# A mixture-of-experts stage: ScalarE's weight rounding moved ahead of its row load, VectorE's second half of the weight remainder moved behind a remainder of the activations

## The chip, the core and the metric

The kernel runs on one core of a Trainium2 chip. The metric is the time of one execution on the device in microseconds (us); the median of several runs is compared. A separate execution, taken with the hardware profiler, gives the rows shown here.

## What is computed

The reference is a convolution-like attention followed by a mixture of experts. The part that the change touches is the second one, for 2048 tokens of 512 numbers, 32 experts and 4 experts per token:

```python
logits = x @ router_w.T                      # 2048 x 32
rw, sel = top_k(softmax(logits), 4)          # weights, normalised to sum 1
for e in range(32):
    h = silu(x @ gate_w[e].T) * (x @ up_w[e].T)      # 512 -> 192
    out += where(sel == e, rw, 0).sum(-1)[:, None] * (h @ down_w[e].T)
```

## The kernel before

An attention stage writes each token's normalised row, with its token number and its routing weights, four times to a table in HBM (`slot_rows`), once under each of its experts. The expert stage then goes over that table in tiles of 128 rows; each tile belongs to one expert. On this input there are 80 tiles for 32 experts, so an expert has two or three tiles. One pass of the stage's loop over a tile `t` is called a turn here (`routed(t, u)` on each engine, with `u = t % 4`). The loop is unrolled over four turns, `U = 4`, and buffers that are named with `u` come in rings of four.

All products are done with each factor split in two parts, a rounded one (`HI`) and the remainder (`LO`); a product is three products of parts. ScalarE rounds, VectorE forms the remainder. The steps of a tile, by engine:

- **ScalarE** (queue ACT): in turn t it first scales and stores the result of tile t-3 in SBUF (`store_y`, L881 and L882), rounds x of tile t+1 (`x_hi`, L868), then applies silu to the gate of tile t (L907). Then it issues the load of x of tile t+5 (`load_tile`, L885), which waits until VectorE has read the token numbers and weights out of the buffer of tile t+1 (`pick_tile`, semaphore `s_tile_rows`, L1263 and L1264). In a turn whose tile is the first of an expert, called a first turn here, it then rounds gate and up of the next expert in two halves (`split_gu_hi`, L808). Then it rounds the activations of tile t-1 (`hid_hi`, L874), and in a first turn the down weights of the next expert (`split_dn_hi`, L814).
- **VectorE** (DVE): `pick_tile` and the remainder of x for tile t+1 (L1253), silu times up for tile t (L1279, L1280), in a first turn the remainder of gate and up in two halves (`split_gu_lo`, L1085), the remainder of the activations of tile t-1 (`hid_lo`, L1257), in a first turn the remainder of down (L1093, L1094).
- **TensorE** (PE): in turn t the down product of tile t-3 (`down_product`, L698) with the transposes of the activations of tile t-2 (`turn_hid`, L691) in its middle, the transposes of x of tile t+1 (L661), gate and up of tile t (L671).
- **GpSimd** (POOL): `add_rows` (L522) adds the 128 result rows of a tile to the output in HBM with an indirect DMA that accumulates. At the first tile of an expert (`alone > 0`) it first waits until every earlier addition has landed, since two experts can add to the same row of the output.
- **SyncE** (SP) loads an expert's weights (1.15 MB) two experts ahead, when the slot's last reader, `split_dn_lo`, is through.

The coupling of POOL with the rest is in these lines. POOL, ahead of the first addition of an expert and ahead of each one:

```python
pool.wait_ge(s_yt, t + 1)
...
for place in range(U):
    done = (t - u) * (16 // U) + (16 if place < u else 0)
    ...
        pool.wait_ge(s_y_out[place], done)
```

and ScalarE, in `store_y`, since the result buffers `yt` are a ring of four:

```python
act.wait_ge(s_y_out[u], (t - u) * (16 // U))
```

The order of the work on each engine is the order of the code; each engine runs its queue in that order.

Of the kernel before, what the change touches and what calls it, by code (L numbers as in the profile page):

```python
# [27 lines left out]
P = 128  # L28
# [19 lines left out]
E_BITS = 5  # L48
# [9 lines left out]
ROWS = REGIONS * REGION  # L58
RING = 2
# [12 lines left out]
U = 1 << U_BITS  # L72
# [3 lines left out]
GU_HALVES = [slice(n * NL * GU // 2, (n + 1) * NL * GU // 2) for n in range(2)]  # L76
# [3 lines left out]
def build(nc, x, ctx_t, taps, skip_d, router_t, weights, down_rest, out):  # L80
    ctx = ExitStack()
    with ctx:
# [168 lines left out]
        s_tile_rows = sem("s_tile_rows")  # L251
# [484 lines left out]
        def _(act):  # L736
# [147 lines left out]
            def load_tile(t, u, start):  # L884
                act.dma_start(xt[u][:, :], slot_rows[bass.ds(start, P), :]).then_inc(s_xt[u], 16)  # L885
# [12 lines left out]
            def routed(t, u):  # L898
                if not early(t, LAG):
                    store_y(t - LAG, (u - LAG) % U)  # L900
                x_hi(t + 1, (u + 1) % U)
                word = act.value_load(act_tab[:, bass.ds(t, 1)], min_val=0, max_val=E * ROWS - 1)  # L902
                following = word & (E - 1)
                act.wait_ge(s_gu, t + 1)
                if not early(t, 2):
                    act.wait_ge(s_hid, t - 1)
                nc.scalar.activation(gate[u % 2][:, :], bank[2 + u % 2][:, 0:INTER], ACT.Silu).then_inc(s_gate, 1)  # L907
                act.wait_ge(s_tile_rows, t + 2)
                load_tile(t + 1 + U, (u + 1) % U, (word >> E_BITS).with_bounds(min_val=0, max_val=ROWS - P))


                with act.If(following > 0):
                    split_gu_hi(following, following % RING)
                if not early(t, 1):
                    hid_hi(t - 1, (u - 1) % U)
                with act.If(following > 0):
                    if not early(t, 2):
                        act.wait_ge(s_y, t - 1)
                    split_dn_hi(following, following % DN_RING)
# [12 lines left out]
        def _(dve):  # L932
# [145 lines left out]
                dve.wait_ge(s_row_f, i + 1)  # L1078
                v.tensor_copy(row_u[m][:, :], row_f[:, :]).then_inc(s_rows, 1)

            def split_gu_lo(e, slot):

                for n, half in enumerate(GU_HALVES):
                    dve.wait_ge(s_gu_hi, e * len(GU_HALVES) + (n + 1))
                    ins = v.tensor_tensor(one(w_gu[LO], slot)[:, half], one(raw, e % RING)[:, half],  # L1085
                                          one(w_gu[HI], slot)[:, half].bitcast(F32), ALU.subtract)
                ins.then_inc(s_gu_lo, 1)

            def split_dn_lo(e, slot):

# [181 lines left out]
            def routed(t, u):  # L1272
                pick_tile(t + 1, (u + 1) % U)
                x_lo(t + 1, (u + 1) % U)
                following = dve.value_load(tile_tab[:, 1, bass.ds(t, 1)], min_val=0, max_val=E - 1)  # L1275
                dve.wait_ge(s_gate, t + 1)
                if not early(t, 2):
                    dve.wait_ge(s_hid_t, t - 1)
                v.tensor_tensor(hid[u % 2][:, 0:INTER], gate[u % 2][:, :], bank[2 + u % 2][:, INTER:GU], ALU.mult)  # L1279
                v.tensor_tensor(hid[u % 2][:, INTER:], gate[u % 2][:, P:], bank[2 + u % 2][:, INTER + P:GU], ALU.mult).then_inc(s_hid, 1)  # L1280
                with dve.If(following > 0):
                    split_gu_lo(following, following % RING)
                if not early(t, 1):
                    hid_lo(t - 1, (u - 1) % U)
                with dve.If(following > 0):
                    split_dn_lo(following, following % DN_RING)
            over_routed(dve, routed)
            last_turn = dve.value_load(count_tab[:, :], min_val=MIN_TILES - U, max_val=MAX_TILES - U)
# [40 lines left out]
```

## Time and profile before

| | |
|---|---|
| median of 3 runs (lowest to highest) | 621.7 us (620.61 to 626.81) |
| the profiled execution's own time | 615.57 us |
| its span, first to last instruction | 613.8 us |
| mean granted TensorE clock | 0.958 |
| expert stage in the trace | from about 258 us to the end |

In the rows that follow the start of an instruction is counted from the start of the span. In a timeline row the bracket at the end is the idle time of the engine just before the instruction, and what ended it; "issue" there means nothing that the profile shows. A releaser is inferred: where the engine that is named had long been done, it was another.

### The profile page before, as it was taken

The page shows a single profiled execution, that of the slowest core. Times are in us where ns is not written, and L with a number is a line of the kernel's source. Part 1 is how long each engine was busy: PE and PEld are TensorE (multiplying, and loading weights), DVE is VectorE, ACT ScalarE, POOL GpSimd, SP SyncE. Part 2 cuts the span into 40 slices and gives each one's busy share as a digit, 9 for nine tenths or more (in the row PEclk, how much of TensorE's full clock was granted, in tenths as well). Part 3 has the DMA queues.
Part 4 walks back from the last instruction along what each step waited for, and adds up shares of the span by engine and source line. Part 5 has one row for each costly group of instructions (what it writes and reads, how often), then busy time and mean ns, then how long its engine had stood idle before and what let it go on. Part 6 is the DMA issues. An engine that isn't in the chain of part 4 may idle for free.

```text
span 613.8 us, 15144 instructions
## 1 busy us (share of the span) xinstructions
PE 543.0 (88%) x2882; PEld 456.6 (74%) x2883; DVE 462.4 (75%) x1294; ACT 388.9 (63%) x852; POOL 290.5 (47%) x343
## 2 busy tenths in 40 slices
PE   3899999999999963489999999999999999999970
PEld 2677777777777743388888888888888988978850
DVE  1999999999999974558677777667776677767630
ACT  4367777777776565057767767666677667666640
POOL 7245776777777636112424335243535335243433
PEclk9999999999999975599999999999999999999995
DMA  6468896776677324468899999998988889879765
GB/s 203 122 219 303 279 296 232 256 225 222 218 231 255 137 106 159 146 219 225 220 227 289 257 233 253 229 266 212 291 208 251 226 221 277 202 216 266 130 108 66
DMA packets 55364, 133.50 MB, mean 217 GB/s; under 512 B 6368, under 2 KB 10592, under 8 KB 51232
## 3 DMA queue, kind: packets, MB, share of 16 engines
q1 hardware_dynamic: 26448, 71.84, 35.2%
q0 software_dynamic: 16640, 38.28, 29.0%
q10 hardware_dynamic: 12240, 22.98, 12.2%
q8 instruction: 12, 0.20, 0.1%
q14 instruction: 24, 0.20, 0.1%
HBM read 79.75 MB, written 53.33 MB: 217 GB/s over the span
## 4 chain that ended last, share of the span: by engine, by line
PE 30%; issue 8%; DVE 6%; ACTq 5%; ACT 5%; DVEq 3%; DMA 2%; POOLq 0%; POOL 0%
PE Y L671 15%; PE bank L698 10%; PE Y L661 3%; DVE w_gu L1085 3%; ACT w_gu L808 3%; ACTq L885 2%; PE bank L691 2%; DVEq L1275 1%; DMA out<-kv,row_now 1%; ACT kv L882 1%; ACTq L902 1%; ACTq L814 1%; DVE hidT L1257 1%; DVEq L1085 0%; DMA kv<-slot_rows 0%
## 5 line engine op out<-in xcount | busy, mean ns | idle before, releaser
L522 POOL DMA_INDIRECT out<-kv,row_now x80 | 129.1, 1613 | 228.0 <-DMA out<-kv,row_now 132.0
L671 PE MATMUL Y<-w_gu,xtT 128*128 x960 | 188.6, 345 | 2.9 <-DVE w_gu L1085 1.2
L559 PE MATMUL Y<-kv,toep 128*128 128x288 f32 x640 | 170.0, 417 | 9.0 <-DVE terms L986 7.4
L671 PEld LDWEIGHTS Y<-w_gu,xtT 128*128 128x128 f32 x960 | 164.5, 190 | 6.3 <-issue 5.5
L559 PEld LDWEIGHTS Y<-kv,toep 128*128 128x128 f32 x640 | 118.3, 192 | 48.9 <-DVE terms L986 11.1
L698 PE MATMUL bank<-w_dn,hidT 128*128 x400 | 126.4, 418 | 10.8 <-issue 4.7
L466 POOL TENSOR_TENSOR kv<-ctx_sb 128x256 f32<-128x256 f32 x128 | 75.5, 618 | 46.0 <-DVE attnT L1012 42.5
L487 POOL DMA_INDIRECT slot_rows<-xn,row_u x64 | 66.2, 1035 | 39.3 <-issue 14.9
L698 PEld LDWEIGHTS bank<-w_dn,hidT 128*128 128x128 f32 x400 | 66.5, 188 | 23.5 <-issue 18.0
L1085 DVE TENSOR_TENSOR w_gu<-raw,w_gu (+1 forms) x64 | 58.5, 955 | 28.7 <-ACT w_gu L808 28.5
L1253 DVE TENSOR_TENSOR xtT<-Y,xtT 128x512 fp32r<-128x512 f32 x81 | 55.8, 689 | 29.7 <-ACT xtT L868 29.7
L874 ACT ACTIVATE hidT<-bank 128x256 fp32r<-128x256 f32 x80 | 30.1, 377 | 64.0 <-DVE picked L1264 50.9
L808 ACT ACTIVATE w_gu<-raw (+1 forms) x64 | 50.6, 838 | 20.9 <-issue 15.7
L868 ACT ACTIVATE xtT<-Y 128x512 fp32r<-128x512 f32 x81 | 47.8, 591 | 16.5 <-PE Y L661 16.5
L882 ACT ACTIVATE kv<-bank,tile_weight 128x512 f32<-128x512 f32 x80 | 54.6, 682 | 0.2 <-issue 0.2
L661 PE MATMUL Y<-ident,kv 128*128 128x128 f32 x324 | 49.5, 276 | 5.6 <-DMA kv<-slot_rows 5.6
L661 PEld LDWEIGHTS Y<-ident,kv 128*128 128x128 f32 x324 | 40.7, 142 | 16.6 <-issue 5.4
L1257 DVE TENSOR_TENSOR hidT<-bank,hidT 128x256 fp32r<-128x256 f32 x80 | 33.7, 421 | 16.4 <-ACT hidT L874 16.3
L973 DVE TENSOR_TENSOR terms<-Y,qT 128x512 f32<-128x512 f32 x64 | 43.7, 683 | 0.3 <-issue 0.3
L1279 DVE TENSOR_TENSOR hid<-gate,Y 128x192 f32<-128x192 f32 x80 | 28.1, 351 | 15.8 <-ACT gate L907 9.3
L995 DVE TENSOR_TENSOR terms<-terms 128x1024 f32<-128x1024 f32 x32 | 39.7, 1239 | 0.1
L907 ACT ACTIVATE gate<-Y 128x192 f32<-128x192 f32 x80 | 26.6, 333 | 15.3 <-PE Y L671 15.2
(137 smaller groups left out, 691.7 us busy)
## 6 DMA issues: line engine op xcount, KB each, us to landing
raw<-weights SPq DMA_DIRECT2D x32, 1024.0 KB, 5.9
kv<-slot_rows ACTq DMA_DIRECT2D x85, 264.0 KB, 6.1
toep<-taps_d SPq DMA_DIRECT2D x32, 256.0 KB, 4.2
slot_rows<-pad_rows SPq DMA_DIRECT2D x8, 792.0 KB, 5.1
ctx_sb<-ctx_t SPq DMA_DIRECT2D x32, 192.0 KB, 4.0
out<-xr SPq DMA_DIRECT2D x16, 256.0 KB, 5.0
raw<-down_rest SPq DMA_DIRECT2D x32, 128.0 KB, 6.8
slot_rows<-pad_rows SPq DMA_DIRECT2D x6, 528.0 KB, 5.2
```

The lines of the kernel that those rows point to most:

```text
L466: g.tensor_tensor(kv[n][:, c, 0:HALF * HC].rearrange("p (d b i) -> p d b i", d=HALF, b=B), base, shifted, ALU.mult)
L487: g.indirect_dma_start(out=slot_rows[:, :], out_offset=bass.IndirectOffsetOnAxis(ap=row_u[m][:, k:k + 1], axis=0), in_=xn2[:, m, :], in_of ...
L522: g.indirect_dma_start(out=out[:, :], out_offset=bass.IndirectOffsetOnAxis(ap=row_now[u][:, 0:1], axis=0), in_=yt[u][:, :], in_offset=None ...
L559: mm = nc.tensor.matmul(Y[:, lo, 0:NPAIR], toep[par * HPT + hp][:, (lo - m) * P:(lo - m + 1) * P], kv[par * HPT + hp][:, m, :], start=(m = ...
L661: mm = nc.tensor.transpose(bank[u % 2][:, c * P:(c + 1) * P], xt[u][:, c * P:(c + 1) * P], ident[:, :])
L671: return nc.tensor.matmul(o, xtT[u % 2][x_part][:, c * P:(c + 1) * P], w_gu[w_part][:, bass.ds(slot, 1), c * GU:(c + 1) * GU].rearrange("p ...
L698: return nc.tensor.matmul(bank[6 + u % 2][:, :], hidT[u % 2][h_part][:, c * P:(c + 1) * P], w_dn[w_part][:, bass.ds(slot, 1), c * L:(c + 1 ...
L808: nc.scalar.activation(one(w_gu[HI], slot)[:, half], one(raw, e % RING)[:, half], ACT.Copy).then_inc(s_gu_hi, 1)
L868: nc.scalar.activation(xtT[u % 2][HI][:, :], bank[u % 2][:, :], ACT.Copy).then_inc(s_xt_hi, 1)
L882: nc.scalar.activation(yt[u][:, :], bank[6 + u % 2][:, :], ACT.Copy, scale=tile_weight[:, bass.ds(t, 1)]).then_inc(s_yt, 1)
L1085: ins = v.tensor_tensor(one(w_gu[LO], slot)[:, half], one(raw, e % RING)[:, half], one(w_gu[HI], slot)[:, half].bitcast(F32), ALU.subtract)
L1253: v.tensor_tensor(xtT[u % 2][LO][:, :], bank[u % 2][:, :], xtT[u % 2][HI][:, :].bitcast(F32), ALU.subtract).then_inc(s_xt_lo, 1)
```

## The change

Three moves, all inside the loop over tiles:

1. On ScalarE `load_tile` with its wait for `s_tile_rows` moves from directly behind silu to behind `hid_hi`. So in a first turn the rounding of gate and up stands directly behind silu, and in every other turn `hid_hi` does.
2. On VectorE, in a first turn, the second half of `split_gu_lo` moves from in front of `hid_lo` to behind it.
3. `split_gu_lo` takes the halves as an argument for that; it signals after the second half as before.

```diff
@@ ScalarE, routed(t, u)
                 nc.scalar.activation(gate[u % 2][:, :], bank[2 + u % 2][:, 0:INTER], ACT.Silu).then_inc(s_gate, 1)
-                act.wait_ge(s_tile_rows, t + 2)
-                load_tile(t + 1 + U, (u + 1) % U, (word >> E_BITS).with_bounds(min_val=0, max_val=ROWS - P))
-
-
                 with act.If(following > 0):
                     split_gu_hi(following, following % RING)
                 if not early(t, 1):
                     hid_hi(t - 1, (u - 1) % U)
+                act.wait_ge(s_tile_rows, t + 2)
+                load_tile(t + 1 + U, (u + 1) % U, (word >> E_BITS).with_bounds(min_val=0, max_val=ROWS - P))
                 with act.If(following > 0):
@@ VectorE
-            def split_gu_lo(e, slot):
-
-                for n, half in enumerate(GU_HALVES):
+            def split_gu_lo(e, slot, halves_of_it=(0, 1)):
+
+                for n in halves_of_it:
+                    half = GU_HALVES[n]
                     dve.wait_ge(s_gu_hi, e * len(GU_HALVES) + (n + 1))
...
-                ins.then_inc(s_gu_lo, 1)
+                if n == 1:
+                    ins.then_inc(s_gu_lo, 1)
@@ VectorE, routed(t, u)
                 with dve.If(following > 0):
-                    split_gu_lo(following, following % RING)
+                    split_gu_lo(following, following % RING, (0,))
                 if not early(t, 1):
                     hid_lo(t - 1, (u - 1) % U)
                 with dve.If(following > 0):
+                    split_gu_lo(following, following % RING, (1,))
                     split_dn_lo(following, following % DN_RING)
```

ScalarE's queue in a first turn, from silu on, before. The rows ISA, REGISTER_ALU and COMPARE_AND_BRANCH are register and wait instructions of the queue; `kv<-slot_rows` is the load of x.

```order
L907 ACTIVATE gate<-Y 128x192 [waits s_hid,s_gu]
L885 ISA [waits s_tile_rows]
L885 DMA kv<-slot_rows 128x528
L912 REGISTER_ALU
L912 COMPARE_AND_BRANCH
L805 REGISTER_ALU
L808 ISA [waits s_raw_ready]
L808 REGISTER_ALU
L808 ACTIVATE w_gu<-raw 128x768
```

The same place of ScalarE's queue in the changed kernel, whose lines 908 and on are those of 912 and on before, down to the next branch:

```order
L808 ACTIVATE w_gu<-raw 128x768
L908 UNCONDITIONAL_BRANCH
L874 ACTIVATE hidT<-bank 128x256 [waits s_hid_t]
L885 ISA [waits s_tile_rows]
L885 DMA kv<-slot_rows 128x528
L914 COMPARE_AND_BRANCH
```

The load and its wait have gone from between silu and the first half of the rounding to between `hid_hi` and the branch around the rounding of down.

VectorE's queue in a first turn, from the second half of the remainder of gate and up, before:

```order
L1085 TENSOR_TENSOR w_gu<-raw,w_gu 128x768
L1281 UNCONDITIONAL_BRANCH
L1257 TENSOR_TENSOR hidT<-bank,hidT 128x256 [waits s_hid_hi]
L1285 COMPARE_AND_BRANCH
L1091 REGISTER_ALU
L1093 ISA [waits s_dn_hi]
```

and in the changed kernel, from the first half (its line 1084 is line 1085 before):

```order
L1084 TENSOR_TENSOR w_gu<-raw,w_gu 128x768
L1281 UNCONDITIONAL_BRANCH
L1257 TENSOR_TENSOR hidT<-bank,hidT 128x256 [waits s_hid_hi]
L1285 COMPARE_AND_BRANCH
L1083 ISA
L1084 ISA [waits s_gu_hi]
L1084 ISA
L1084 TENSOR_TENSOR w_gu<-raw,w_gu 128x768
L1091 REGISTER_ALU
L1093 ISA [waits s_dn_hi]
```

`hid_lo` now stands between the two halves; the number of its instructions and of its branches is the same.

## Rows read from the trace of the kernel before

**Rows 1.** The stretch 300 to 580 us by engine: length, busy time (instructions), clock, DMA

```profile
300.00:580.00 280.00, 270.56 (x1542) 240.13 (x1541) 204.12 (x582) 190.27 (x417) 110.28 (x68) 1.00 0.91 237
```

**Rows 2.** Waits from 265 to 610 us: total us, times, longest us

```profile
POOL out L522 <- DMA out<-kv,row_now: 132.0, 23, 6.9
POOL out L522 <- issue: 61.5, 46, 25.3
POOL out L522 <- ACT kv L882: 34.5, 11, 6.8
...
ACT hidT L874 <- DVE picked L1264: 50.9, 30, 2.3
```

**Rows 3.** POOL's timeline, additions of tiles 17 to 19, of 67, and the last

```profile
350.43 2.07 POOL L522 DMA_INDIRECT out<-kv,row_now  x1 [6.18 <-DMA out<-kv,row_now]
352.80 1.56 POOL L522 DMA_INDIRECT out<-kv,row_now  x1 [0.30 <-issue]
360.29 1.73 POOL L522 DMA_INDIRECT out<-kv,row_now  x1 [5.93 <-DMA out<-kv,row_now]
...
553.01 1.56 POOL L522 DMA_INDIRECT out<-kv,row_now  x1 [1.40 <-issue]
...
603.05 1.56 POOL L522 DMA_INDIRECT out<-kv,row_now  x1 [0.30 <-issue]
```

**Rows 4.** The additions from issue to landing: the one at 352.80 us

```profile
DMA to landing us min/median/max: 6.6/6.6/6.6
```

**Rows 5.** The same over the whole expert stage, all 80

```profile
DMA to landing us min/median/max: 4.8/6.8/9.4
```

**Rows 6.** ScalarE's timeline, first turn 19, turn 20, start of first turn 21

```profile
339.81 0.33 ACT L907 ACTIVATE gate<-Y 128x192 f32<-128x192 f32 x1
340.69 1.58 ACT L808 ACTIVATE w_gu<-raw  x2 [0.54 <-issue]
...
343.48 0.68 ACT L882 ACTIVATE kv<-bank,tile_weight 128x512 f32<-128x512 f32 x1
...
344.52 0.34 ACT L907 ACTIVATE gate<-Y 128x192 f32<-128x192 f32 x1
345.84 0.34 ACTq L885 DMA_DIRECT2D kv<-slot_rows  x1
346.53 0.39 ACT L874 ACTIVATE hidT<-bank 128x256 fp32r<-128x256 f32 x1 [1.67 <-DVE picked L1264]
346.90 0.20 ACT L881 ACTIVATE row_now<-tile_rows 128x1 uint32 x1
...
348.07 0.33 ACT L907 ACTIVATE gate<-Y 128x192 f32<-128x192 f32 x1
```

**Rows 7.** VectorE's timeline, end of the reading of tile 21's weights

```profile
345.56 0.08 DVE L1264 DVE_READ_ACCUMULATOR picked<-kv,tile_ids  x1
```

**Rows 8.** Loads of x from 262 to 590 us, issue to landing

```profile
DMA to landing us min/median/max: 2.7/6.2/8.9
```

**Rows 9.** POOL's timeline, additions of tiles 1 to 3

```profile
280.08 1.59 POOL L522 DMA_INDIRECT out<-kv,row_now  x1 [5.63 <-issue]
283.23 1.56 POOL L522 DMA_INDIRECT out<-kv,row_now  x1 [1.56 <-issue]
290.88 1.56 POOL L522 DMA_INDIRECT out<-kv,row_now  x1 [6.09 <-DMA out<-kv,row_now]
```

**Rows 10.** ScalarE's timeline, turns 0 to 4: splits, and results of tiles 1 and 2

```profile
262.20 0.33 ACT L907 ACTIVATE gate<-Y 128x192 f32<-128x192 f32 x1 [3.33 <-PE Y L671]
...
263.30 1.58 ACT L808 ACTIVATE w_gu<-raw  x2 [0.77 <-issue]
...
274.79 1.58 ACT L808 ACTIVATE w_gu<-raw  x2 [0.74 <-SPq L350]
...
277.58 0.68 ACT L882 ACTIVATE kv<-bank,tile_weight 128x512 f32<-128x512 f32 x1
...
281.03 0.67 ACT L882 ACTIVATE kv<-bank,tile_weight 128x512 f32<-128x512 f32 x1
```

**Rows 11.** TensorE's timeline, gate and up of tile 2

```profile
266.56 1.67 PE L671 MATMUL Y<-w_gu,xtT 128*128 x8 [1.23 <-DVE w_gu L1085]
```

**Rows 12.** ScalarE's timeline, the result of tile 67

```profile
550.72 0.69 ACT L882 ACTIVATE kv<-bank,tile_weight 128x512 f32<-128x512 f32 x1
```

## The prediction

> **What bounds the kernel now.** I read the busy time of the expert stage first, then the waits, then the timelines of the engines that wait. TensorE looks like the bound: it is busy 270.56 of 280 us [rows 1]. But the waits show who is never ahead. POOL's additions to the output account for nearly all of its idle time, and most of that is the wait of one addition for the landing of others [rows 2]. In POOL's timeline the pattern repeats from tile 3 to the end [rows 3]. An expert's first addition (350.43, 360.29) stands behind 5.9 to 6.2 us of idle time; the next ones of the expert follow with 0.30 us idle. Of the 80 additions 31 stand behind more than 4 us (tiles 3, 5, 8 and so on to 76: every first tile of an expert but the very first), 41 behind 0.30 to 0.33. What ends the long wait is the landing: the addition at 352.80 took 6.6 us to land [rows 4], so until 359.4, and the next expert's first one starts 0.9 us later. It isn't the result. Tile 17's was written by ScalarE at 343.48 to 344.16 [rows 6], over 6 us ahead of its addition at 350.43. (The waits view puts 34.5 us of these gaps down to ScalarE; there too the result had been written long before.)
>
> So POOL has a chain of its own: an expert takes (tiles - 1) x 1.86 us (1.56 and 0.30), one landing and 0.9 us. Results that come earlier do not shorten it. It runs from 283.23 [rows 9] to the last addition at 603.05 [rows 3] and the end behind it, in 31 links of one landing each.
>
> TensorE and ScalarE run at nearly the same pace, 280 us for 68 tiles or 4.12 us each [rows 1], since the ring of four result buffers holds them back where they get too far ahead and their own waits do the rest. Their own chain is ScalarE's. From one first turn's silu to the next, 339.81 to 348.07 [rows 6], it needs 8.26 us for two tiles, where TensorE's busy time is 270.56 / 68 = 3.98 per tile, or 7.96.
>
> **The change part by part.** In a first turn the rounding of gate and up starts 0.88 us (340.69 - 339.81) or 1.10 us (263.30 - 262.20) behind the start of silu, with ScalarE idle for 0.54 to 0.77 of it [rows 6, 10]. The queue issues the load there, 0.34 us and its address registers. Taken away, the rounding starts between 0.34 us (the issue alone) and 0.54 us (the idle time in the shorter case) sooner; I take 0.5, since the registers go along. Behind `hid_hi` the load is issued while ScalarE still has the second half of the rounding (0.8 us) and `hid_hi` to do, so it costs nothing; without that cover it would cost the same 0.5 and the gain would be gone.
>
> In the turn behind a first turn ScalarE now waits 1.67 us in front of `hid_hi` for VectorE's reading of the next weights [rows 6], which ends at 345.64 [rows 7]. 30 such waits sum to 50.9 us [rows 2]. In the changed order `hid_hi` fills this idle time, but the wait stays: the load, `store_y` and everything behind them still stand behind it. What goes is the 0.37 us between the starts of `hid_hi` and `store_y` (346.53 to 346.90). VectorE's work is the same in sum; `hid_lo` comes one half (about 0.9 us) sooner, the second half of gate and up about 0.4 us later relative to the first, which nobody waits for at that point: the expert's first product is two turns away.
>
> So ScalarE's chain gets some 0.9 us shorter per expert (0.5 and 0.37), over 31 experts up to 27 us, more than TensorE has to give. Whether any of it reaches the end is decided by POOL's chain, and there only two places take it.
>
> The start: POOL waits for results until tile 2. The additions of tiles 1 and 2 follow their results (done at 278.26 and 281.70) by 1.8 and 1.5 us [rows 9, 10]; from tile 3 on the landings rule. Tile 2's result comes earlier by 0.5 us through turn 0, whose rounding TensorE waits for (1.23 us at 266.56 [rows 11]), by 0.5 us through the rounding of turn 3 at 274.79 ahead of tile 1's result, by 0.37 in turn 4, and a little by `hid_hi` in turn 1. That is 1.4; I take 1.5. The bounds are 0 (the load finds no cover) and 2.2.
>
> Tile 67: its addition stands behind 1.40 us instead of 0.30 [rows 3] because its result ends at 551.41 [rows 12], 1.6 us ahead of the issue, the same distance as at tile 2. With ScalarE ahead by more than a microsecond by then, this 1.1 us goes. The other short irregularities (three of 0.8) have no result to wait for.
>
> The sum is -1.5 - 1.1 = -2.6 us against the profiled execution: 615.57 becomes 613.0. The median of the runs lies 6.1 us above that execution; the difference carried over gives 621.7 - 2.6 = 619.1.
>
> What stays unknown is the landing. It varies from 4.8 to 9.4 us around 6.8 [rows 5], the DMA engines are busy 0.91 of the time [rows 1], and the weight loads will move against the additions, since ScalarE and VectorE run ahead until the ring stops them. A change of the mean by 0.1 us is 3.1 us over 31 links. The trace gives no sign for it; I take 0, with 0.25 either way, or 7.8 us.
>
> The loads of x are issued later in every turn, by 1 to 2 us. They land in 6.2 us, 8.9 at most [rows 8], and are wanted four turns later, 4 x 4.12 = 16.5 us, so nothing waits for them. The Trainium skill (DMA: Bandwidth & Descriptors, Rules for kernel authors) says to issue a DMA early, compute, and wait late; that rule speaks against this move, and had the loads no slack its price would be an estimated 1.5 us x 80 = 120 us, by the rows it is nothing.
>
> **The rivals.** *ScalarE's chain is the bound after all.* For it: its 8.26 against 7.96 per pair, and results that reach POOL only 1.6 us ahead in places. Then TensorE's idle time goes: 280 - 270.56 = 9.44 us in 68 tiles, 11 us in 80, and 610.7. Against it: POOL's 31 links would have to shrink together by 8.4 us, 0.27 each.
>
> *The additions land later* (the other side). ScalarE and VectorE, no longer late, hand back a weight slot sooner, and the 1.15 MB load falls fully on the last addition of an expert. The place is the landing that ends each link, the price 31 us per microsecond of mean landing. It passes the gain from 0.08 us on, and a mean of 0.4 us more gives 12.4 - 2.6 = +9.8, or 631.5. Against it: the weight loads already overlap additions in most links. The Trainium skill (DMA: Bandwidth & Descriptors, Queues, rings and completion order) says that each DMA engine goes round between the queues that have work, a packet at a time; by that rule a landing lengthens with what the other queues hold at the moment, and the spread of 4.8 to 9.4 us agrees with it.
>
> *The load finds no cover.* ScalarE's queue stops at the semaphore of `hid_hi` or of the load long enough that the rounding of down starts late; the 0.5 us is paid in the same turn again. Then the start gains nothing, and 621.7 stays.
>
> **How the numbers follow.** The forecast has a chance of 0.70, ScalarE's chain 0.13, later landings 0.08, no cover 0.09. One per cent, 6.2 us, is about what a measurement of this kernel can tell from no change. The forecast's own range by the landing is 619.1 - 7.8 to 619.1 + 7.8, 611.3 to 626.9. It holds most of no cover; to reach the first rival's 610.7 with its spread the low end goes to 609, and the high end stays at 626.5. Faster by over 1% (under 615.5) needs the first rival or landings 0.12 us shorter: 0.13 and 0.2 x 0.70, 0.27. Slower by over 1% (over 627.9) needs landings 0.28 us longer: 0.09. The rest is 0.64.
>
> **What would show it.** In the changed kernel's profile the rounding of gate and up starts about 0.35 to 0.6 us behind silu; the wait that the profile now puts in front of `hid_hi` stands in front of `store_y`, with fewer microseconds; the addition of tile 2 starts near 281.7 and that of tile 67 has 0.3 us in front; and POOL still has 31 long gaps, while ScalarE's waits for the ring (landing of an addition) grow. If POOL's long gaps shrink in sum by more than 8 us, or a good part of them ends with a result instead of a landing, the forecast's mechanism is wrong; if the rounding starts no sooner, the first step is.

## Result

The changed kernel is slower.

| | before | after |
|---|---|---|
| median of the runs, us | 621.15 (614.87 to 626.81) | 634.42 (633.14 to 645.31) |
| ratio, 95% interval | | 1.028 (1.021 to 1.035) |
| span of the profiled execution, us | 613.8 | 633.2 |

Medians in this document can contain runs that the machine disturbed; the ratios leave those out, and where too few others are left no ratio is given and the lowest time stands beside the median.

In the profile after, TensorE has less to do in the same stretch, 256.08 us in place of 270.56 [rows 1], and the DMA engines too, 0.85 in place of 0.91. The columns are those of [rows 1]. TensorE's mean granted clock in the stretch was 0.96 in place of 1.00, so it ran at the lower of its two levels, 1.2 and 2.4 GHz, for a small part of it. It stood idle for 23.9 of the 280 us, and what ended the links was not its work but the landings, as the rows below show.

```profile
300.00:580.00 280.00, 256.08 (x1429) 230.42 (x1428) 185.71 (x537) 178.08 (x385) 102.38 (x63) 0.96 0.85 224
```

The waits from 265 to 630 us (columns as in [rows 2]) show the two things that the change did to ScalarE: its wait for VectorE's reading no longer stands in front of the activations (`hidT`, 50.9 us before) but in front of `store_y` (`row_now`, 17.1 us), and there it now waits 43.9 us for landings of additions, since its ring of four results is full.

```profile
POOL out L522 <- DMA out<-kv,row_now: 121.2, 20, 10.0
...
POOL out L522 <- ACT kv L882: 45.5, 9, 8.3
ACT row_now L881 <- DMA out<-kv,row_now: 43.9, 12, 8.4
...
ACT row_now L881 <- DVE picked L1264: 17.1, 13, 2.0
```

POOL's timeline after. The first two rows answer to [rows 9], the row at 574.84 and the last to [rows 3]. In between stand a last addition of an expert (323.83), the next expert's two (333.69, 335.84) and the first of the one after that; then the longest gap of the stage.

```profile
282.88 1.56 POOL L522 DMA_INDIRECT out<-kv,row_now  x1 [1.25 <-issue]
290.20 1.56 POOL L522 DMA_INDIRECT out<-kv,row_now  x1 [5.76 <-DMA out<-kv,row_now]
...
323.83 1.56 POOL L522 DMA_INDIRECT out<-kv,row_now  x1 [0.30 <-issue]
333.69 1.85 POOL L522 DMA_INDIRECT out<-kv,row_now  x1 [8.30 <-ACT kv L882]
335.84 1.57 POOL L522 DMA_INDIRECT out<-kv,row_now  x1 [0.30 <-issue]
345.26 1.56 POOL L522 DMA_INDIRECT out<-kv,row_now  x1 [7.85 <-issue]
...
409.92 2.22 POOL L522 DMA_INDIRECT out<-kv,row_now  x1 [0.30 <-issue]
422.10 2.29 POOL L522 DMA_INDIRECT out<-kv,row_now  x1 [9.96 <-DMA out<-kv,row_now]
...
574.84 1.56 POOL L522 DMA_INDIRECT out<-kv,row_now  x1 [0.31 <-issue]
...
622.89 1.56 POOL L522 DMA_INDIRECT out<-kv,row_now  x1 [0.30 <-issue]
```

Two of these brackets do not name the landing: the one at 333.69 names ScalarE and the one at 345.26 `issue`. The result added at 333.69 had been written by 324.94, though, and by their records the additions at 323.83 and 335.84 landed after 9.04 and 8.56 us, 0.82 and 0.86 us ahead of these starts. In all 31 links, before and after, the result had been written 4.2 us or more ahead of the expert's first addition.

The last addition starts at 622.89 in place of 603.05, 19.84 us later. Taking for each expert the time from the issue of its last addition to its landing, the 31 links sum to 220.2 us in place of 200.4: 19.8 more, 7.10 us in the mean in place of 6.46. That is the whole loss. From a landing to the next expert's first addition the 31 links take 28.5 us in sum in both executions, so nothing else grew there. The landings of all additions together did not get longer; their median over the stage is 6.1 us (6.8 before [rows 5]):

```profile
DMA to landing us min/median/max: 4.4/6.1/11.3
```

So only some landings are long, and these end links. The addition at 409.92 is the longest: 422.10 less it, less the 0.92 us from a landing to the next start, is 11.3. The row of the two additions of the next expert, at 333.69 and 335.84:

```profile
DMA to landing us min/median/max: 8.6/8.6/8.7
```

What is beside them is seen in SyncE's queue, which hands out the weight loads. After:

```profile
287.39 0.34 SPq L344 DMA_DIRECT2D raw<-weights  x1
...
326.35 0.34 SPq L344 DMA_DIRECT2D raw<-weights  x1
...
334.98 0.34 SPq L344 DMA_DIRECT2D raw<-weights  x1
...
412.23 0.34 SPq L344 DMA_DIRECT2D raw<-weights  x1
```

Before, the loads of the same experts as the first two:

```profile
287.78 0.34 SPq L344 DMA_DIRECT2D raw<-weights  x1
...
328.78 0.34 SPq L344 DMA_DIRECT2D raw<-weights  x1
```

and POOL's row of the last addition that answers to the one at 323.83, with the next expert's first:

```profile
325.06 1.56 POOL L522 DMA_INDIRECT out<-kv,row_now  x1 [0.30 <-issue]
332.49 1.56 POOL L522 DMA_INDIRECT out<-kv,row_now  x1 [5.87 <-DMA out<-kv,row_now]
```

Before, the load at 328.78 begins 3.72 us behind the addition at 325.06, and the next expert follows after 5.87 us of idle time. After, the load at 326.35 begins 2.52 us behind the addition at 323.83, and the idle time is 8.30. The load at 334.98 begins 0.86 us ahead of the addition at 335.84 (7.85), the one at 412.23 begins 2.31 us behind the last addition of its expert at 409.92 (9.96, a landing of 11.3 us). Over four experts, from the first to the second row of SyncE, the loads take 38.96 us in place of 41.00, so 0.5 us less for an expert, while POOL's additions gain less than half of that: from [rows 9] to the rows above, 283.23 to 325.06 is 41.83 us before, 282.88 to 323.83 is 40.95 after. The loads catch up with the additions that they had followed at a distance.

### The profile page after: what moved, and what is told of

Read it like the earlier page. It is cut to its first block and busy times, and to the rows that moved or that the text cites. A ratio compares the mean times of both kernels' runs of the same rounds, so it can differ in the third digit from the quotient of the medians.

```text
span 633.2 us, 15144 instructions
## 1 busy us (share of the span) xinstructions
PE 547.9 (87%) x2882; PEld 464.8 (73%) x2883; DVE 459.3 (73%) x1294; ACT 391.4 (62%) x852; POOL 291.5 (46%) x343
## 5 line engine op out<-in xcount | busy, mean ns | idle before, releaser
L671 PE MATMUL Y<-w_gu,xtT 128*128 x960 | 194.8, 353 | 23.5 <-ACT xtT L868 17.1
L671 PEld LDWEIGHTS Y<-w_gu,xtT 128*128 128x128 f32 x960 | 170.1, 196 | 27.4 <-issue 26.6
L698 PEld LDWEIGHTS bank<-w_dn,hidT 128*128 128x128 f32 x400 | 68.9, 193 | 12.9 <-issue 9.4
L881 ACT ACTIVATE row_now<-tile_rows 128x1 uint32 (+1 forms) x80 | 15.9, 199 | 93.5 <-DMA out<-kv,row_now 43.9
L1084 DVE TENSOR_TENSOR w_gu<-raw,w_gu (+1 forms) x64 | 61.1, 957 | 16.8 <-ACT w_gu L808 16.2
```

The source lines that it names most:

```text
L671: return nc.tensor.matmul(o, xtT[u % 2][x_part][:, c * P:(c + 1) * P], w_gu[w_part][:, bass.ds(slot, 1), c * GU:(c + 1) * GU].rearrange("p ...
L698: return nc.tensor.matmul(bank[6 + u % 2][:, :], hidT[u % 2][h_part][:, c * P:(c + 1) * P], w_dn[w_part][:, bass.ds(slot, 1), c * L:(c + 1 ...
```

## The experiments

The theories, in the order in which they came up. **Theory 1**: the weight loads now run beside the last addition of an expert and stretch its landing. **Theory 2**: ScalarE's new wait for landings in its ring is the cause. **Theory 3**: VectorE's part is. **Theory 4**, theory 1 made sharper after the first four runs: what counts is when a load begins, and ScalarE's chain and POOL's were nearly as long as each other. **Theory 5**: the overlap counts, not the start. **Theory 6**: the size of the load's rows makes the stretch. **Theory 7**: the new order of ScalarE is harmful by itself. Landings given below are those of the experts' last additions, mean over 31 links, taken from the records of issues and landings; a link's landing is also seen in POOL's timeline, as the next expert's first start less the last one's start less 0.92 us, as long as POOL itself is not late.

### Which part

Each engine's move alone, the other engine as before.

> ScalarE's move alone (split of gate and up, then hid_hi, then the load of x), VectorE as before. Theory 1 (weight loads now begin beside the last addition of an expert and stretch its landing): ScalarE's part alone lets the split and with it the weight load come earlier, so most of the loss is here, 628 to 636 us, with landings of the experts' last additions of 6.9 us or more in the mean. Theory 3 (VectorE's second half behind the low part of hid delays what hands out the weights): without VectorE's part the time is that of before, 619 to 623 us.

Measured: 639.3 us in the median, 626.7 at the lowest, against 616.7 for the kernel before on that chip. No ratio could be formed; the lowest time lies just under the 628 to 636 of theory 1.

> VectorE's split of the low part alone, ScalarE as before. Theory 1: VectorE has the low part of hid some tenths sooner and the weight load some tenths later, and no load begins within 3 us of a last addition as long as ScalarE's order is the old one: 617 to 624 us. Theory 3: the loss is VectorE's, 628 to 636 us.

Measured: ratio 0.997 (0.990 to 1.005); landings 6.33 us. VectorE's part costs nothing, theory 3 falls, and so ScalarE's is what moves the time. That rests on this elimination, as ScalarE's run gave no ratio.

### Without the bytes of the loads

Both kernels here leave out most of each weight load from the third expert on, so their results are not the reference's.

```diff
-load_expert(n * RING + slot, slot)
+load_part(n * RING + slot, slot)   # raw[:, slot, 0:P] and raw[0:REST, slot, WHOLE:WHOLE + P] alone
```

> The kernel after the change with each weight load from the third expert on cut to 128 of its 2,048 columns and 128 of those of the rest (all other weights stay those of the first two experts, so the results are not the reference's). Theory 1: with no weight load in flight each last addition lands in 4.8 to 5.8 us, as the undisturbed ones do now, in place of 7.10 in the mean: 31 links by 1.3 to 2.3 us, 40 to 70 us less, 565 to 595 us, and equal to the kernel before with the same cut within 1%. Theory 2 (ScalarE now waits for landings in its ring of four ahead of the loads of x and of the split, and that wait makes the additions late): the cut helps, but the kernel after stays some 10 us or more above the kernel before with the same cut.

Measured: 603.1 us, ratio to the kernel before 0.980 (0.971 to 0.989); landings 5.27 us.

> The kernel before the change with the same cut of the weight loads (the results are not the reference's). Theory 1: 31 links by 0.7 to 1.7 us less (6.46 us in the mean falls to 4.8 to 5.8), 570 to 600 us, the same as the kernel after with the cut within 1%. Theory 2: 10 us or more below the kernel after with the cut.

Measured: 617.1 us, ratio 1.003 (0.999 to 1.007); landings 4.87 us. Without the bytes the long landings are gone in both. But theories 1 and 2 both miss: the kernel before gains nothing from landings 1.6 us shorter, and the changed kernel is then 14 us faster than it. POOL's timeline of the kernel before with small loads shows why:

```profile
340.77 1.56 POOL L526 DMA_INDIRECT out<-kv,row_now  x1 [4.13 <-DMA out<-kv,row_now]
343.43 1.56 POOL L526 DMA_INDIRECT out<-kv,row_now  x1 [1.10 <-issue]
348.96 1.56 POOL L526 DMA_INDIRECT out<-kv,row_now  x1 [3.97 <-DMA out<-kv,row_now]
351.67 1.56 POOL L526 DMA_INDIRECT out<-kv,row_now  x1 [1.16 <-issue]
```

The second addition of an expert no longer follows after 0.30 us. It stands behind 1.10 or 1.16, because of its result. ScalarE writes that one from 341.13 to 341.81:

```profile
341.13 0.68 ACT L886 ACTIVATE kv<-bank,tile_weight 128x512 f32<-128x512 f32 x1
```

that is 1.62 us ahead of the addition at 343.43, the distance that marks a wait for a result in [rows 9, 10]. Of the 46 additions from tile 4 on that are not an expert's first, 5 follow at once in this kernel and 41 in the kernel before with full loads. ScalarE's chain of the old order is then the bound. In the changed kernel with small loads ScalarE is ahead again here, and 24 of the 46 follow at once:

```profile
345.77 1.56 POOL L526 DMA_INDIRECT out<-kv,row_now  x1 [4.30 <-ACT kv L886]
347.63 1.56 POOL L526 DMA_INDIRECT out<-kv,row_now  x1 [0.30 <-issue]
353.59 1.56 POOL L526 DMA_INDIRECT out<-kv,row_now  x1 [4.40 <-ACT kv L886]
```

An expert of two tiles takes 7.82 us here (353.59 - 345.77) and 8.19 there (348.96 - 340.77). So the change does shorten ScalarE's chain, by at least 14 / 31 = 0.45 us per expert. At least, because the changed kernel with small loads has TensorE busy for 275.18 of the 280 us, so that TensorE is nearly the limit there (columns of [rows 1]):

```profile
300.00:580.00 280.00, 275.18 (x1602) 249.45 (x1600) 205.16 (x601) 196.69 (x430) 114.73 (x70) 1.00 0.72 143
```

With full loads the chain of the old order was about as long as POOL's, since the kernel before takes the same time with either, and it set the distance between loads and additions.

### Where the load begins

The first pair binds the load to an addition. At the last one of the expert four before, on the kernel before:

```diff
+ends = pool.value_load(tile_tab[:, 3, bass.ds(t + 1, 1)], min_val=0, max_val=1)   # POOL, behind the issue
+with pool.If(ends > 0):
+    pool.sem_inc(s_last, 1)
...
+pool.sem_inc(s_last, 2)                                                          # POOL, once, ahead of the loop
...
+sp.wait_ge(s_last, (n - 1) * RING + (slot + 1))                                  # SyncE
 load_expert(n * RING + slot, slot)
```

> The kernel before the change, with one wait more on SyncE: each weight load from the third in the expert stage on begins when POOL has issued the last addition of the expert four before it (POOL signals it behind the issue). Theory 4: what lengthens a landing is a load of 1,024 KB that begins in the stretch from 1 us ahead of a last addition's issue to 2.8 us behind it (in the kernel after, 8.0 to 11.3 us for most of these; in the kernel before no load begins there). Here nearly all do: 25 or so links at 8 to 10 us in place of 6.5, 40 to 90 us more, 655 to 705 us. Theory 5: where in the expert the load begins doesn't matter, as each last addition shares the queues with some load anyway: 612 to 630 us.

Measured: 711.4 us, ratio 1.156 (1.144 to 1.169); landings 8.76 us, 21 of 31 over 8 us. Nothing in ScalarE's or VectorE's order differs from the kernel before. A pair of rows of POOL's timeline, and SyncE's row between them:

```profile
389.23 1.56 POOL L524 DMA_INDIRECT out<-kv,row_now  x1 [0.30 <-issue]
398.86 1.56 POOL L524 DMA_INDIRECT out<-kv,row_now  x1 [8.07 <-DMA out<-kv,row_now]
```

```profile
389.51 0.34 SPq L345 DMA_DIRECT2D raw<-weights  x1
```

A load 0.28 us behind the addition leaves 8.07 us of idle time. Theory 5 falls. The 31 landings are 71 us longer in sum than before. The time exceeds the range expected because additions other than an expert's first also started 2.58 us apart in the mean, 2.11 before, some 23 us in all: POOL now reads a table value behind every issue (idle times of about 0.6 us in place of 0.30 in most of them), and some results came late.

At the first addition of the expert four before, on the kernel after (`s_first` counted by POOL ahead of that issue, the same wait on SyncE):

> The kernel after the change, with one wait more on SyncE: a weight load begins no sooner than the first addition of the expert four before it is issued, which is 1.9 us ahead of the last addition of an expert of two tiles and 3.7 us ahead for three. Theory 4: no load begins in the harmful stretch, the landings of last additions come back to 6 to 7 us, and the time to 605 to 622 us. Theory 5: the overlap is as before it, and the time stays at 628 to 640 us.

Measured: 630.4 us, ratio 1.025 (1.016 to 1.034); landings 6.82 us, none over 8.0. The long landings are gone as theory 4 says, but most of the short ones of 5 to 6 us went with them: each load, begun about half a microsecond ahead of an expert's first addition, is still running when the last one is issued. The mean counts (a sum of 211.5 us in place of 200.4), and the expectation of 605 to 622 missed it.

The next six runs let SyncE keep the distance by itself. POOL signals once an expert, and SyncE counts steps before it looks for the earlier load:

```diff
+sp.wait_ge(s_first, (n - 1) * RING + (slot + 1))
+for _ in range(90):                     # 70, 90, 120, 140
+    sp.sem_inc(s_pause, 1)
 landed((slot - 1) % RING, n if slot else n - 1)
```

> The kernel after the change, the load bound in time again, but by SyncE itself: POOL signals only once an expert, ahead of its first addition, and SyncE then counts 90 steps (78 ns each on POOL in the run before, so some 7 us) before it looks for the earlier load's landing and hands out the next. A load so begins 2.9 us or more behind the last addition of the expert five before, and POOL pays one step an expert in place of a table load for every addition. Theory 4: landings of last additions as in the run with POOL's steps, 5.5 to 6.0 us in the mean (7.10 in the kernel after), none over 8.2; the additions' chain is then shorter than ScalarE's, and the time that of the kernel after with small loads and a little, 602 to 614 us, faster than the kernel before. Theory 7: 628 to 640 us.

Measured: 630.0 us, ratio 1.016 (1.004 to 1.028); landings 6.93 us. This execution holds the comparison within itself, since the count came out shorter than meant and experts of three tiles got their load too soon. POOL's timeline:

```profile
409.09 1.56 POOL L527 DMA_INDIRECT out<-kv,row_now  x1 [0.30 <-issue]
419.73 1.78 POOL L527 DMA_INDIRECT out<-kv,row_now  x1 [9.08 <-issue]
421.81 1.56 POOL L527 DMA_INDIRECT out<-kv,row_now  x1 [0.30 <-issue]
428.14 1.56 POOL L527 DMA_INDIRECT out<-kv,row_now  x1 [4.77 <-DMA out<-kv,row_now]
...
443.59 1.56 POOL L527 DMA_INDIRECT out<-kv,row_now  x1 [0.30 <-issue]
455.04 2.06 POOL L527 DMA_INDIRECT out<-kv,row_now  x1 [9.89 <-DMA out<-kv,row_now]
```

and SyncE's loads:

```profile
410.27 0.34 SPq L345 DMA_DIRECT2D raw<-weights  x1
...
424.82 0.34 SPq L345 DMA_DIRECT2D raw<-weights  x1
...
444.61 0.34 SPq L345 DMA_DIRECT2D raw<-weights  x1
```

A load 1.18 us behind the last addition (410.27 - 409.09): 9.08 us idle. One 3.01 us behind (424.82 - 421.81): 4.77. One 1.02 us behind: 9.89. The eight links with a load from 1 us ahead to 2.5 us behind land in 9.56 us in the mean, the other 22 in 5.99.

> The kernel before the change with the same count on SyncE. Theory 4: its landings shorten to 5.5 to 6.2 us, and ScalarE's chain of the old order ends last, as with small loads: 614 to 622 us, no faster than the kernel before, and 5 to 14 us slower than the kernel after with the same count. Theory 7: faster than the kernel after with the count.

Measured: 621.9 us, ratio 0.994 (0.977 to 1.012); landings 6.35 us. It was not 5 to 14 us slower than the kernel after with the same count but rather faster (0.994 against 1.016, with intervals that overlap), the order that theory 7 gives. With 90 steps the loads of that kernel still met eight last additions and here only one, so this pair does not part theories 4 and 7; the pair with 120 steps does.

> The kernel after the change with 70 steps on SyncE, some 1.6 us sooner: 3.1 us or more behind the last addition for an expert of two tiles, but only 1.3 us for one of three, inside the harmful stretch. Theory 4: experts of three tiles have landings of 8 to 10 us where ScalarE's releases don't come later by themselves, and the time lies between those of the kernel after and of 90 steps, 608 to 630 us. If the start of a load doesn't matter: the same as with 90 steps.

Measured: 655.4 us, ratio 1.046 (1.025 to 1.067): slower than the range expected, and slower than with 90 steps as the start of the load demands: 23 of the 30 links had a load in that stretch.

> The kernel after the change with 120 steps on SyncE. A step took 65 ns and not 78, so that 90 steps put the loads at 2.5 us and more behind the last addition of an expert of two tiles (landings of 5.1 to 6.2 us) but at 1.0 to 2.2 us for three (8.3 to 10.7 us). 30 steps more move both by 1.95 us: to about 4.5 and 3.0 us. Theory 4: no landing of a last addition over 8 us, 5.5 to 6.2 us in the mean, and the time at 602 to 616 us, below the kernel before. Theory 7 (the new order of ScalarE is harmful by itself): 625 us or more.

Measured: 613.7 us, ratio 0.996 (0.992 to 1.000); all twelve runs lie from 610.1 to 617.9. Landings 6.43 us, above the 5.5 to 6.2 expected, one of them, 8.1, over 8. **The change costs nothing once the loads keep their distance**, and theory 7 falls. This is the lowest median of the complete versions: some 20 us below the kernel after, whose order of ScalarE and VectorE it has unchanged, and the same as the kernel before within 1%. POOL's timeline around the same experts:

```profile
405.70 1.56 POOL L527 DMA_INDIRECT out<-kv,row_now  x1 [0.30 <-issue]
412.59 1.56 POOL L527 DMA_INDIRECT out<-kv,row_now  x1 [5.33 <-ACT kv L888]
414.45 1.59 POOL L527 DMA_INDIRECT out<-kv,row_now  x1 [0.30 <-issue]
421.75 1.56 POOL L527 DMA_INDIRECT out<-kv,row_now  x1 [5.71 <-DMA out<-kv,row_now]
```

```profile
408.27 0.34 SPq L345 DMA_DIRECT2D raw<-weights  x1
...
419.43 0.34 SPq L345 DMA_DIRECT2D raw<-weights  x1
```

The loads begin 2.57 and 4.98 us behind the last additions, and the idle times are 5.33 and 5.71.

> The kernel before the change with 120 steps on SyncE. Theory 4: landings of 5.8 to 6.4 us, ScalarE's chain of the old order as long as before: 612 to 622 us, the same as the kernel before within 1% and 3 to 12 us slower than the kernel after with 120 steps. Theory 7: faster than that kernel.

Measured: 617.0 us, ratio 0.998 (0.994 to 1.002), all twelve runs from 614.7 to 618.8; landings 6.37 us. With loads held alike the changed order is 3.4 us faster in the median, at the low edge of the 3 to 12 expected. The landings of the changed kernel stayed at 6.43 us, where small loads had given 5.27, so that POOL's chain still hides most of the 14 us. A load that begins 5 us behind one last addition may end beside the next; no run tests that.

> The kernel after the change with 140 steps on SyncE, 1.3 us later than with 120: loads at 4.3 us or more behind every last addition, but their ends come 1.3 us later too, beside the next expert's last addition. Theory 4: landings of 5.8 to 6.8 us, none over 8.2, 606 to 622 us. Theory 7: 625 us or more.

Measured: 619.4 us, ratio 1.006 (1.002 to 1.010); landings 6.55 us, one of them, 9.0, over the 8.2 expected at most. As expected, a little worse than 120.

An earlier form of the bound let POOL count (a table load behind every addition, and 56 steps behind an expert's last):

> The kernel after the change, where a weight load begins no sooner than about 3.5 us behind the issue of the last addition of the expert five before it (POOL counts 56 small semaphore steps, 43 ns each by its rows, while it waits for landings anyway, and then signals SyncE). Theory 4: this keeps the loads out of the stretch in which a landing ends only with the load (begun 1 us ahead to 2.5 us behind the issue), and leaves them where the kernel before has them (2.9 us behind and later): no landing of a last addition over 8 us, 6.0 to 6.6 us in the mean, 608 to 622 us. Rival, theory 7 (the loss is in the new order of ScalarE itself, such as the later loads of x, and the long landings only go with it): 628 to 640 us.

Measured: 643.2 us, ratio 1.041 (1.030 to 1.052); landings 5.56 us.

> The kernel before the change with the same bound on its weight loads. Theory 4: hardly any load of it begins sooner, so the landings and the time stay as they are: 608 to 622 us, within 1% of the kernel before. It tells what the bound itself costs (the steps of POOL and the signal).

Measured: 646.2 us, ratio 1.047 (1.038 to 1.057); landings 5.72 us. The bound itself cost the kernel before some 26 us, which neither expectation had: POOL's steps took 78 ns each, not 43, so that 56 of them are 4.4 us, and its table load stands between additions, 0.67 us in place of 0.30. From a landing to the next expert's first addition now pass 1.78 us in the mean in the kernel after and 1.70 in the kernel before, 0.92 in either without the bound. So POOL's own count ends most of the links in both kernels, and that no loss is left between the two does not speak for theory 4 against 7.

```profile
345.93 1.56 POOL L524 DMA_INDIRECT out<-kv,row_now  x1 [5.41 <-ACT kv L890]
348.16 1.56 POOL L524 DMA_INDIRECT out<-kv,row_now  x1 [0.67 <-issue]
```

### Two that told less

The load in four DMAs of 2 KB rows:

```diff
-sp.dma_start(raw[:, slot, 0:WHOLE], ...)
+for part in range(4):
+    columns = slice(part * WHOLE // 4, (part + 1) * WHOLE // 4)
+    sp.dma_start(raw[:, slot, columns], ...)
```

> The kernel after the change, with the 1,024 KB of a weight load in four DMAs of 512 columns each, so that a packet is 2 KB (0.09 us each by the SyncE queue's rows of that size) and not 8 KB (0.31 us). The same bytes at the same point. Theory 6, the mechanism inside theory 4: a DMA engine takes the packets of the queues in turn, so that each of the 16 packets of an addition (8 rows read and written on each engine) waits for one packet of the load: 16 times 0.31 is 5.0 us on top of 4.8, and 16 times 0.09 is 1.4. The last additions land in 5.5 to 6.5 us, and the time goes to that of ScalarE's chain, 600 to 614 us, below the kernel before. If only the bytes in flight count, the landings stay at 7 us and the time at 628 to 640 us.

Measured: 639.0 us, ratio 1.036 (1.026 to 1.045).

> The kernel before the change with the same four DMAs of 2 KB rows. Theory 6: the landings of last additions fall from 6.46 to 5.3 to 6.2 us, but ScalarE's chain then ends last, as in the run with small loads (617 us): 612 to 620 us, and so slower than the kernel after with the same DMAs by 5 to 14 us. If only the bytes count: unchanged, 611 to 622 us, and faster than the kernel after with them.

Measured: 638.9 us in the median, 621.9 at the lowest, no ratio. Theory 6 falls: with smaller rows the changed kernel gets neither to the 600 to 614 us expected nor below the one before.

ScalarE slowed, with the same rounding of the down weights in four pieces:

```diff
-nc.scalar.activation(one(w_dn[HI], slot), one(raw, e % RING)[:, NL * GU:], ACT.Copy).then_inc(s_dn_hi, 1)
+for part in range(4):
+    first, end = part * 2 * L // 4, (part + 1) * 2 * L // 4
+    ins = nc.scalar.activation(one(w_dn[HI], slot)[:, first:end], ...)
+ins.then_inc(s_dn_hi, 1)
```

> The kernel after the change with ScalarE's rounding of the down weights in four instructions of 256 columns (379 ns each by the row of that size, 1.5 us) in place of one of 1,024 (1.05 us): the same work, 0.46 us more of ScalarE per expert, as much as the change gave it by the two runs with small loads (14 us over 31 experts). Theory 4: ScalarE no longer gets ahead of the additions, the loads stay out of the harmful stretch for longer, and the kernel is faster than the kernel after in spite of the added time: 612 to 626 us. Theory 7: ScalarE is later still, 632 to 645 us.

Measured: ratio 1.013 (0.998 to 1.028), 634.3 us in the median, 623.5 at the lowest. It lies between theories 4 and 7 and tells them apart only weakly, in favour of 4: more work for ScalarE did not make the kernel slower than the kernel after, 1.028.

### The links of the executions together

Counting the 30 links from the second on by whether a weight load began from 1 us ahead of the last addition's issue to 2.5 us behind it (starts from SyncE's and POOL's rows, landings from their records):

```
kernel                      load in that stretch   others        sum of 31 landings
before                       0                     30: 6.45 us   200.4
after                        7: 9.17 us            23: 6.50      220.2
before, load at last        27: 9.19                3: 5.27      271.6
VectorE's part alone         1: 6.88               29: 6.32      196.2
after, load at first         0                     30: 6.83      211.5
after, 70 steps             23: 8.31                7: 6.12      240.4
after, 90 steps              8: 9.56               22: 5.99      214.8
before, 90 steps             1: 6.15               29: 6.35      196.7
after, 120 steps             0                     30: 6.43      199.3
before, 120 steps            0                     30: 6.38      197.4
after, 140 steps             0                     30: 6.46      202.9
```

In the kernel after, seven such links at 2.67 us more are 18.7 of its 19.8 us. The stretch was drawn from the first traces, and its edge is not sharp: with 70 steps four loads that began 1.9 to 2.1 us behind met landings of 4.9 to 5.7 us, the only such load of two other kernels in the table, 2.37 us behind, one of 6.2 and one of 6.9, and from 2.5 to 2.8 us behind landings from 5.0 to 9.0 occur.

## Why the prediction was wrong

**POOL's chain as the bound: right, but it was not alone.** The time moved by what the 31 landings moved, 19.8 of 19.84 us, and results that come earlier did not shorten it. But "Their own chain is ScalarE's" stood beside it as a chain with room, and the run with small loads showed it to be about as long as POOL's: shorter landings gave the kernel before nothing. The pages of the profile point the same way: of the chain that ended last, `DMA out<-kv,row_now` made 1% of the span before and 13% after, TensorE's instructions 30% and 17%.

**The rounding 0.5 us sooner, `hid_hi` out of the wait: right.** The start behind silu is 0.52 us (336.73 to 337.25) in place of 0.88, with 0.19 us idle; the mean over the first turns is 0.47 in place of 1.00. The wait stands in front of `store_y`. ScalarE's chain got shorter by at least 0.45 us per expert by the two runs with small loads, half of the 0.9 that were summed up; more could not show there.

```profile
335.37 0.20 ACT L881 ACTIVATE row_now<-tile_rows 128x1 uint32 x1 [1.25 <-DVE picked L1264]
...
336.73 0.33 ACT L907 ACTIVATE gate<-Y 128x192 f32<-128x192 f32 x1
337.25 1.58 ACT L808 ACTIVATE w_gu<-raw  x2 [0.19 <-issue]
```

**The start, -1.5 us: right within the stage, hidden in the total.** Silu of turn 0 began at 263.48 in this execution, 1.28 us later than in [rows 10], before any moved instruction had run; the result of tile 2 began at 280.68, 0.35 sooner than there. The turns gave 1.63 us, and the addition of tile 2 came 0.35 us sooner.

**Tile 67, -1.1 us: right there, and lost elsewhere.** Its addition stands behind 0.31 us in place of 1.40. But from tile 3 on the steps within experts take 91.2 us in sum, 90.9 before, so the chain did not gain it.

**The loads of x later, no cost: right.** The run with 120 steps has them in the new place and is not slower than the kernel before.

**The landing, "I take 0, with 0.25 either way": this is the step that failed.** It measured +0.64 us in the mean of the 31 links, 19.8 us. The rival of later landings, given a chance of 0.08, came true, at 0.64 in place of the 0.4 that gave its 631.5. "The trace gives no sign for it" was wrong: the trace of before had the sign in two views that were not laid side by side, the starts of the weight loads and of the last additions. No load there begins nearer than 2.9 us behind one or 3.6 us ahead of one. With that distance next to a term that makes ScalarE and VectorE, who release the loads, faster by some tenths per expert, the direction could have been read: the loads reach the additions within four experts. What was said against that rival, that the loads already overlap additions in most links, is true and beside the point: by the table above what counts is when, seen from the addition's issue, the load begins. (For the high end of its range the prediction has 626.9 by its sum and 626.5 in the same paragraph; nothing hangs on that.)

The Trainium skill (DMA: Bandwidth & Descriptors, Queues, rings and completion order) says that a DMA engine takes a whole packet of several descriptors from one queue before it goes to the next. By that rule an addition that still has most of its rows to move would wait for the load's packets; the traces agree as far as this: in the run with the load at the last addition, the 27 additions met by a load land near the end of the load's last packet, 0.7 us apart in the mean. In the kernel after the seven lie 1.1 us apart. That smaller rows help is not borne out by any run. How the queues share an engine within a load, and so why such a landing is long, stays open.

## What to carry to other kernels

Where a chain of DMA landings is the bound, look for each landing at what the other queues begin around its issue, and at which engine releases that: a change that only makes the releasing engine faster can move the loads into the landings. An engine that gains on the bound needs a pace for what it triggers; here a wait on an otherwise idle queue turned 634 into 614 us without touching the order of the work. And when a suspected cost is taken away and nothing gets faster, look for a second chain of about the same length, as in the kernel before with small loads.

## What the runs showed of the hardware

- The landing of an accumulating indirect DMA of 256 KB, an expert's last, depended on when a load of 1,024 KB began next to it. It took 4.9 and 5.3 us in the mean with small loads, and 5.1 to 7.5 us in the kernel before, where every load began 2.9 us or more behind its issue or 3.6 us or more ahead. Beside a load that began 0.2 to 1.4 us behind its issue it took 6.8 to 10.9 us, 9.19 in the mean (the run with the load at the last addition). The landing and the end of the load's last packet lay 0.7 us apart there in the mean.
- A step of a semaphore counter took 78 ns on GpSimd (the runs in which POOL counts) and 60 ns on SyncE by the records of the steps, so that 90 and 120 steps were 5.4 and 7.2 us.
